# Rows and combine weights loaded during the last expert, into the block of its front buffers

## The diff under test

The front buffers of `experts` are now views into one block, `arena`, allocated outside of it. In the last expert, when the front work of all experts is done, SyncE loads the rows and the combine weights of all 32 batches into this block, two batches at a time in 16 steps, woven between its other issues. `combine` loads only `o2`, into 16 buffers without a ring, in four groups (units 0-1, 2-4, 5-9, 10-15) with a semaphore each; TensorE waits for a whole group at its first unit. VectorE writes the sums in place into the rows, and the stores go from there.

```diff
+ARENA = NB * (R * D + S)
...
+        arena = sb("arena", [P, ARENA])
+        late = [sem("late_h2"), sem("late_combT")]
...
+def late_views(arena):
+    return (arena[:, 0:NB * R * D].rearrange("p (b x) -> p b x", b=NB),
+            arena[:, NB * R * D:ARENA].rearrange("p (b s) -> p b s", b=NB))
...
-    yk = sb("yk", [P, TE, D + DB])
+    yk = front(P, 1, TE, D + DB)[:, 0]
...
+        def load_late(n):
+            b = slice(2 * n, 2 * n + 2)
+            if n == 0:
+                sp.wait_ge(s2_lo, 2 * NQ * NE)
+                sp.wait_ge(t_c, NQ * NE)
+            sp.dma_start(h2c[:, b, :], g["h2_d"].rearrange("b p r d -> p b (r d)")[:, b, :]).then_inc(g["late"][0], 16)
+            sp.dma_start(cTc[:, b, :], g["combT_d"].rearrange("b p s -> p b s")[:, b, :]).then_inc(g["late"][1], 16)
...
+                if f is None and name in ("up", "down") and i % 2 == 1 and late < NB // 2:
+                    for n in range(late, min(late + (1 if name == "up" else 3), NB // 2)):
+                        load_late(n)
+                        late = n + 1
...
-        for n in range(NP):
-            u = n % DEPTH
-            if n >= DEPTH:
-                sp.wait_ge(c_mm, n - DEPTH + 1)
-            sp.dma_start(o2[u][:, :, :, 0:D], g["o2_d"]...[n]).then_inc(s_ld[u], 16)
-            sp.dma_start(cT[u][:, :, :], g["combT_d"]...[n]).then_inc(s_ld[u], 16)
-            if n >= DEPTH:
-                sp.wait_ge(c_ev, n - DEPTH + 1)
-            sp.dma_start(h2[u]..., g["h2_d"]...[n]).then_inc(s_ld[u], 16)
+        for i, done in enumerate(s_ld):                      # LOADS = (0, 2, 5, 10, NP)
+            for n in range(LOADS[i], LOADS[i + 1]):
+                sp.dma_start(o2[:, n, :, 0:D], g["o2_d"]...[n]).then_inc(done, 16)
...
+        pe.wait_ge(g["late"][1], 16 * NP)
         for n in range(NP):
-            u = n % DEPTH
-            pe.wait_ge(s_ld[u], 48 * (n // DEPTH + 1))
+            if n in LOADS:
+                i = LOADS.index(n)
+                pe.wait_ge(s_ld[i], 16 * (LOADS[i + 1] - LOADS[i]))
...
-                    ins = v.scalar_tensor_tensor(ob[n][:, b, r, :], t[:, b, r, 0:D], rz[:, w, b, r:r + 1],
-                                                 h2[u][:, b, r, :], ALU.mult, ALU.add)
+                    row = h2[:, 2 * n + b, r, :]
+                    ins = v.scalar_tensor_tensor(row, t[:, b, r, 0:D], rz[:, w, b, r:r + 1], row, ALU.mult, ALU.add)
```

More of the change, by code:

```diff
@@ L1132, in experts, with front @@
     DB = D - P
-    yk = sb("yk", [P, TE, D + DB])
-    ykT = sb("ykT", [F, 2, TE * P])
-    mT = sb("mT", [F, 2, ROWS])
-    ws = sb("ws", [F, 2, E2 * D])
+    at = [0]
+    def front(p, *dims):
+        n = int(np.prod(dims))
+        at[0] += n
+        return g["arena"][0:p, at[0] - n:at[0]].rearrange(
+            "p (a b c) -> p a b c", b=dims[-2], c=dims[-1])
+    yk = front(P, 1, TE, D + DB)[:, 0]
+    ykT = front(F, 1, 2, TE * P)[:, 0]
+    mT = front(F, 1, 2, ROWS)[:, 0]
+    ws = front(F, 1, 2, E2 * D)[:, 0]
     sqj = sb("sqj2", [P, E2, D])
@@ L1140, in experts @@
     s_sr = sb("s_sr", [P, E2])
-    se = [sb(f"se{i}", [P, E2, D]) for i in two]
-    seT = sb("seT", [F, 2, TE, P])
+    se = [front(P, 1, E2, D)[:, 0] for i in two]
+    seT = front(F, 2, TE, P)
     lm = [sb(f"lm{i}", [P, 4, P]) for i in two]
@@ L1145, in experts @@
     md = sb("md", [P, 4])
-    exc = sb("exc", [P, TE, P])
+    exc = front(P, 1, TE, P)[:, 0]
     exd = [sb(f"exd{i}", [P, 4, P]) for i in two]
@@ L1152, in experts @@
     cmT = sb("cmT", [P, TE, P])
-    dm = sb("dm", [P, TE, P])
+    dm = front(P, 1, TE, P)[:, 0]
     sAh = sb("sAh", [P, E2, ROWS], F32R)
@@ L1189, in experts @@
     block = ctx.enter_context(nc.Block())
+    h2c, cTc = late_views(g["arena"])
+    assert at[0] == ARENA
     S2_BANKS = (2, 5, 6, 3)
@@ L1244, in load_w2 @@
             sp.dma_start(w2r[e % 2][:, :, :], g["w2"].rearrange("k e (c p) n -> k e p c n", p=P)[k, e]).then_inc(s_w2[e % 2], 16)
+        def load_late(n):
[5 more added lines that the diff above has]
+            sp.dma_start(cTc[:, b, :], g["combT_d"].rearrange("b p s -> p b s")[:, b, :]).then_inc(g["late"][1], 16)
         def run(order, k, f, more):
+            late = 0
             if k is None:
@@ L1283, in run @@
                     load_front(f + 1)
-                elif name == "back":
+                if f is None and name in ("up", "down") and i % 2 == 1 and late < NB // 2:
+                    for n in range(late, min(late + (1 if name == "up" else 3), NB // 2)):
+                        load_late(n)
+                        late = n + 1
+                if name == "back":
                     sp.wait_ge(x_ev, 1)
@@ L1805, in combine @@
     NP = NB // 2
-    DEPTH = 5
     XW = D + 1
-    o2 = [sb(f"o2b{i}", [P, 2, GQ, XW]) for i in range(DEPTH)]
-    cT = [sb(f"cTb{i}", [P, 2, S]) for i in range(DEPTH)]
-    h2 = [sb(f"h2b{i}", [P, 2, R, D]) for i in range(DEPTH)]
+    LOADS = (0, 2, 5, 10, NP)
+    o2 = sb("o2b", [P, NP, 2 * GQ, XW])
     rz = sb("rzb", [P, 4, 2, R])
[L1812 to L1816, removed]
+    h2, cT = late_views(g["arena"])
+    h2 = h2.rearrange("p b (r d) -> p b r d", r=R)
+    s_st = sem("stored")
+    s_ld = [sem(f"loaded{i}") for i in range(len(LOADS) - 1)]
+    c_mm, c_rz, c_ev = sem("tokens_mm"), sem("ones_and_rz"), sem("tokens_out")
     block = ctx.enter_context(nc.Block())
@@ L1821, in _ @@
     def _(sp):
-        for n in range(NP):
-            u = n % DEPTH
-            if n >= DEPTH:
-                sp.wait_ge(c_mm, n - DEPTH + 1)
-            sp.dma_start(o2[u][:, :, :, 0:D], g["o2_d"].rearrange("t e s b q d -> t (e s) b q d")[n]).then_inc(s_ld[u], 16)
-            sp.dma_start(cT[u][:, :, :], g["combT_d"].rearrange("(t b) p s -> t p b s", b=2)[n]).then_inc(s_ld[u], 16)
-            if n >= DEPTH:
-                sp.wait_ge(c_ev, n - DEPTH + 1)
-            sp.dma_start(h2[u][:, :, :, :].rearrange("p b r d -> p b (r d)"),
-                         g["h2_d"].rearrange("(n b) p r d -> n p b (r d)", b=2)[n]).then_inc(s_ld[u], 16)
+        for i, done in enumerate(s_ld):
+            for n in range(LOADS[i], LOADS[i + 1]):
+                sp.dma_start(o2[:, n, :, 0:D], g["o2_d"].rearrange("t e s b q d -> t (e s) (b q) d")[n]).then_inc(done, 16)
     @block.tensor
     def _(pe):
-        pe.wait_ge(s_one, 1)
+        pe.wait_ge(c_rz, 1)
+        pe.wait_ge(g["late"][1], 16 * NP)
         for n in range(NP):
-            u = n % DEPTH
-            pe.wait_ge(s_ld[u], 48 * (n // DEPTH + 1))
+            if n in LOADS:
+                i = LOADS.index(n)
+                pe.wait_ge(s_ld[i], 16 * (LOADS[i + 1] - LOADS[i]))
             if n >= 4:
@@ L1845, in _ @@
                         ins = nc.tensor.matmul(bank[2 * (n % 4) + b][32 * q:32 * q + 32, r * XW:(r + 1) * XW],
-                                               cT[u][:, b, c:c + 32], o2[u][:, b, q, :], start=True, stop=True)
+                                               cT[:, 2 * n + b, c:c + 32], o2[:, n, GQ * b + q, :], start=True, stop=True)
             ins.then_inc(c_mm, 1)
@@ L1851, in _ @@
         v = nc.vector
-        for i in range(DEPTH):
-            ins = v.memset(o2[i][:, :, :, D], 1.0)
-        ins.then_inc(s_one, 1)
+        v.memset(o2[:, :, :, D], 1.0).then_inc(c_rz, 1)
+        dve.wait_ge(g["late"][0], 16 * NP)
         for n in range(NP):
-            u, w = n % DEPTH, n % 4
+            w = n % 4
             t = pair[w][:, :].rearrange("p (b x) -> p b x", b=2)[:, :, 0:R * XW].rearrange("p b (r d) -> p b r d", r=R)
@@ L1861, in _ @@
             v.reciprocal(rz[:, w, :, :], t[:, :, :, D]).then_inc(c_rz, 1)
-            dve.wait_ge(c_rz, n + 1)
-            dve.wait_ge(s_ld[u], 48 * (n // DEPTH + 1))
+            dve.wait_ge(c_rz, n + 2)
             for b in two:
                 for r in two:
-                    ins = v.scalar_tensor_tensor(ob[n][:, b, r, :], t[:, b, r, 0:D], rz[:, w, b, r:r + 1],
-                                                 h2[u][:, b, r, :], ALU.mult, ALU.add)
+                    row = h2[:, 2 * n + b, r, :]
+                    ins = v.scalar_tensor_tensor(row, t[:, b, r, 0:D], rz[:, w, b, r:r + 1], row, ALU.mult, ALU.add)
             ins.then_inc(c_ev, 1)
@@ L1874, in _ @@
             act.dma_start(g["out"].rearrange("(n b) (p r) d -> n p b (r d)", b=2, r=R)[n],
-                          ob[n][:, :, :, :].rearrange("p b r d -> p b (r d)")).then_inc(s_st, 16)
+                          h2[:, 2 * n:2 * n + 2, :, :].rearrange("p b r d -> p b (r d)")).then_inc(s_st, 16)
         act.wait_ge(s_st, 16 * NP)
```

## What the kernel has to compute

```python
xg = xn.reshape(b, G, g, d)
comb1 = softmax(logits1.reshape(b, G, g, E1 * S1), -1)        # per token, over 8 x 16 slots
...                                                           # eight experts, one after the other
out = jnp.einsum('bGPd,bGgP->bGgd', out2.reshape(b, G, E1 * S1, d), comb1)
...
h = layernorm_attention_out                                   # (32, 256, 192), fp32
h = h + ffn(layernorm(h))
```

## Where the time went without the edit

| | |
|---|---|
| median of 3 runs | 1605.45 us (1605.35 to 1615.05) |
| the profiled execution, its own time | 1606.93 us |
| its span in the trace | 1605.2 us |
| TensorE busy over the span | 1362.6 us (85%) |
| VectorE / ScalarE / GpSimd busy | 901.6 / 699.4 / 425.3 us |
| first load of `combine` issued | 1515.58 us |
| first matmul of `combine` | 1522.74 us |
| moved by DMA over the span | 146.95 MB, mean 92 GB/s |

### Profiler output for the unedited kernel

The page is one execution under the profiler, slowest core; times in us unless marked ns, Lnnn a source line. Parts: engine busy times, 40 slices in busy tenths (PEclk is TensorE's granted clock), DMA queues, the critical chain, the costliest instruction groups (busy, mean ns, idle before and its releaser), DMA issues. The chain is left out here.

```text
span 1605.2 us, 26843 instructions
## 1 busy us (share of the span) xinstructions
PE 1362.6 (85%) x9528; PEld 1084.7 (68%) x9528; DVE 901.6 (56%) x1851; ACT 699.4 (44%) x1480; POOL 425.3 (26%) x343
## 2 busy tenths in 40 slices
PE   4389999999788874699999999999999999999544
PEld 2266666666566653678878789788788897887522
DVE  7637777777855553645547546455475465552233
ACT  5365565565234442354544435435445354342000
POOL 3504443334432221122222122221322222222000
PEclk9999999999899997899999999999999999999876
DMA  1000000000022224042522523425225243232499
GB/s 37 0 1 21 21 21 21 21 13 19 27 88 106 106 106 143 1 127 70 160 72 80 162 79 110 127 73 159 72 78 162 78 125 115 73 114 79 122 361 310
DMA packets 150887, 146.95 MB, mean 92 GB/s; under 512 B 9553, under 2 KB 145842, under 8 KB 150802
## 3 DMA queue, kind: packets, MB, share of 16 engines
q1 hardware_dynamic: 146450, 139.53, 28.9%
q10 hardware_dynamic: 4352, 6.29, 1.1%
HBM read 91.26 MB, written 41.94 MB: 83 GB/s over the span
## 5 line engine op out<-in xcount | busy, mean ns | idle before, releaser
L1771 POOL TENSOR_TENSOR x_w1l<-x_w1r,x_w1h 128x1024 fp32r<-128x1024 f32 x64 | 152.1, 2376 | 405.9 <-ACT x_w1h L1672 405.9
L1732 ACT ACTIVATE x_gl<-pair,x_b1T 128x512 f32<-128x512 f32 x128 | 88.1, 688 | 260.1 <-PE pair L1433 259.1
L1449 PE MATMUL pair<-x_w2r,x_av 128*128 128x192 f32 x1024 | 178.5, 328 | 6.9 <-DVE x_av L1602 6.3
L1449 PEld LDWEIGHTS pair<-x_w2r,x_av 128*128 128x128 f32 x1024 | 167.7, 191 | 15.2 <-DVE x_av L1602 8.0
L1602 DVE SCALAR_TENSOR_TENSOR x_av<-pair,x_b1T,x_gl 128x512 f32<-128x512 f32 x128 | 95.5, 750 | 142.4 <-ACT x_gl L1732 140.5
L1429 PE MATMUL pair<-x_sAh,x_w1h 128*128 128x512 f32 x256 | 114.6, 448 | 11.5 <-POOL x_w1l L1771 6.8
L808 DVE RECIPROCAL a_rden<-a_den 96x512 f32<-96x512 f32 x32 | 107.0, 3343 | 2.7 <-ACT a_den L949 2.7
L1430 PE MATMUL pair<-x_sAl,x_w1h 128*128 128x512 f32 x256 | 102.1, 399 | 0.0
L1431 PE MATMUL pair<-x_sAh,x_w1l 128*128 128x512 f32 x256 | 101.9, 398 | 0.0
L1433 PE MATMUL pair<-x_sB,x_w1l 128*128 128x512 f32 x256 | 101.5, 397 | 0.0
L1432 PE MATMUL pair<-x_sB,x_w1h 128*128 128x512 f32 x256 | 101.5, 396 | 0.0
(11 more groups left out here) (210 smaller groups left out, 3007.1 us busy)
## 6 DMA issues: line engine op xcount, KB each, us to landing
x_w1r<-in_L_ffn_w SPq DMA_DIRECT2D x64, 256.0 KB, 3.2
x_w1r<-in_L_ffn_w SPq DMA_DIRECT2D x128, 128.0 KB, 3.0
yn_d<-a_qp SPq DMA_DIRECT2D x16, 768.0 KB, 3.5
x_yk<-yn_d SPq DMA_DIRECT2D x16, 768.0 KB, 6.5
x_w2r<-in_L_ffn_w SPq DMA_DIRECT2D x32, 384.0 KB, 3.3
x_oS<-x_os SPq DMA_DIRECT2D x128, 96.0 KB, 2.2
o_d<-x_os SPq DMA_DIRECT2D x64, 192.0 KB, 2.0
c_o2b<-o_d SPq DMA_DIRECT2D x16, 768.0 KB, 9.2
```

The lines of the kernel that those rows point to most:

```text
L1449: ins = mm(out, av[:, (NHC * e + h) % (NHC + 2), cols], w2r[e % 2][:, h, :], start=h == 0, stop=h == NHC - 1)
L1732: f_(gl[n % 2][:, :], bank[2 + n % 2][:, :], ACT.Gelu_apprx_tanh, bias=b1T[:, c:c + 1]).then_inc(u_gl, 1)
L1771: p.tensor_tensor(w1l[j % 2][:, :, :, :].rearrange("p a c n -> p (a c n)"), w1r[j % 2][:, :, :, :].rearrange("p a c n -> p (a c n)"), w1h[ ...
```

## A guess before measuring

DMA was taken to bound the combine stage. Loads with stores take 43 us, to about 1560 with first latency; then 17 us of matmuls, 1.6 on VectorE and about 3 for the last store give 1581 us, range 1573 to 1591.

## Timing with the edit

Change in run time: -1.6%.

The kernel takes 1583.76 us (median of 4 runs, 1580.95 to 1585.53) against 1605.40 us before (4 runs beside them, 1605.15 to 1615.05). The ratio is 0.984, 95% interval 0.982 to 0.987: 1.6% faster. The profiled execution has a span of 1580.2 us; that of before had 1605.2.

The account below looks back on a forecast made before the run.

Parts of the forecast that it names:

- The combine stage is bounded by DMA: Combine stage, 1515.6 to 1605.2 us: DMA engines busy throughout its middle at 362 GB/s, TensorE busy 9.01 of 20 us.
- 10.5 MB there are 29 us at 362 GB/s: Combine stage: rows and weights, 640 KB a unit, leave it, which takes out 29 us of DMA time.
- The last expert has room, 0 to 2 us: Last expert: DMA moves only 92 GB/s, so the moved loads, adding about 175 GB/s, cost 0 to 2 us.
- The strongest rival to the forecast: Last expert: late loads on SyncE's queue delay eight weight loads by 5 us each, 1621 us; slower by over 1%: 0.03.
- a tail behind the last group of loads: End of combine: after loads end about 1560, six units' matmuls 17 us, VectorE 1.6, last store about 3: 1581 us.
- all `o2` loads issued at once: Combine stage: all o2 loads are issued at once; 12.6 MB with about 3 MB of stores take 43 us.

## Afterwards

### Why the prediction was right

**The main cause.** The kernel became faster because 10.5 MB of loads left the combine stage, which DMA bounds, for the last expert, where the DMA engines had room. With these loads put back and everything else of the change kept, the combine stage took 94.83 us instead of 66.78: the move is worth 28.05 us. The rest of the restructuring costs 94.83 - 89.62 = 5.21 us, the difference of two lengths that the traces show: six units instead of one are left when the last loads are in, so the end behind them takes 15.1 us instead of 7.1, and the last loads are in 2.9 us sooner. So 22.8 us are left of the gain, beside 21.6 us between the medians. The gain was forecast as 24 us to 1581; measured were 1583.76.

**The combine stage is bounded by DMA, and 10.5 MB there are 29 us at 362 GB/s: right.** It was 28.05 us. The waits of TensorE point the same way: it stood 50.7 us behind loads before and 35.1 after. The Trainium skill, page "DMA: Bandwidth & Descriptors", section "Specifications", gives about 358 GB/s as the share of one core at the memory. By that the 10.5 MB would be an estimated 29 us too. The rates that the traces show over long stretches, 345 to 363 GB/s, agree with it to within 4%, but in a short one (1558 to 1562 us after the change) 381 GB/s were moved, so the figure is not a hard bound for loads and stores together.

**The last expert has room, 0 to 2 us: right, it was 0.** That stage took 86.60 us with the late loads and 86.60 without. Both had a mean granted clock of 0.92 there, as had three more profiles, that of the kernel before among them, with 86.4 to 86.8 us; so single profiles leave room for some 0.4 us. The last expert's weights and shuffles landed up to 1.0 us later, and TensorE waited 5.7 us for the split weights in both. The strongest rival to the forecast was that the late loads would delay each of eight weight loads by 5 us with no slack, and the kernel would take 1621 us: by their medians the delays were a fifth of that at most, and the slack covered them.

**Part of it comes back in a tail behind the last group of loads: right in kind, with its two terms off in opposite ways.** The forecast was that the last six of the 16 units, which wait for one group of loads, leave a serial end of matmuls, VectorE and a store. The last group was forecast to be in 44 us after the first load was issued; it was in after 50.9 (1513.43 to 1564.30). Between the loads came the stores of ten units, 3.9 MB, where 3 had been put; the rate was 348 GB/s, not 362; and the landing of the last packets took about 2 us more, in which the engines moved 79 GB/s (1562 to 1564 us). The tail was forecast as 21.6 us with 2.80 us of matmuls for each of six units; it was 15.9. Only the first units ran at the low clock (0.50 of full speed, that is 1.2 GHz, from 1562 to 1567 us), after TensorE had stood idle for 10.60 us; then it rose (0.89 from 1567 on), the six took 10.47 us and not 17, and VectorE set the pace with about 1.5 us a unit. The 2.80 us were read from one unit of the kernel before, while in the same trace other units took less, down to 1.51 (the one that starts at 1531.53 us). The errors, 6.5 us and 5.7, nearly cancel. The terms add up to 1581.6, recorded as 1581, a stage of 65.4 us beside the measured 66.8: that it came out so close is luck. That a group makes the tail is shown: with a semaphore for every unit the stage took 58.4 us, and 6.1 us followed the last unit's load instead of 15.9. The forecast also had all `o2` loads issued at once. SyncE took 39 us to issue them, which cost nothing: the DMA engines were busy throughout.

**What the groups are for.** To wait for each unit's load takes 16 semaphores, to wait for four groups takes four. The Trainium skill, page "DMA: Bandwidth & Descriptors", section "Why a DMA increments its semaphore by 16 and not by 1", says that loads in flight on one semaphore can't be told apart by their counts; that is why a group can be waited for only as a whole. No run here had loads in flight that share a semaphore and are waited for one by one; what the runs show is the price of the groups, 8.4 us of this stage. The kernel that showed it made do with five new semaphores and eleven whose earlier use was over.

### What to carry to other kernels

If the last stage is bounded by DMA, what it loads that doesn't depend on the stage before can go into any earlier stretch with idle DMA, given dead buffers to hold it; the worth is bytes over the rate of the bounded stage. Then look at how the remaining loads are signalled: a coarse last group turns the end into a serial tail, so give every load a semaphore, from an earlier stage whose final counts are known if need be (8.4 us of the stage here). To make only the last groups small should go the same way, but was not tried. Where whole times scatter by more than the effect, compare the stage's length between two events of the trace; here it was 66.77 and 66.78 us in two profiled runs whose spans differ by 15. Look at the granted clock in the stage first: the last expert took 83.38 us at a mean clock of 0.96 and 86.4 to 86.8 us at 0.92 in all other profiles.

### What the runs showed of the hardware that was not expected

- Loads alone and loads with stores move at different rates at the same busy share of the DMA engines: 336 GB/s (loads of `o2` alone, 1516 to 1525 us after the change) and 345 (all three kinds of load, 1522 to 1531 us with rows and weights put back) against 361 with stores between. The kinds of load differ by little, the stores by more; what makes the difference was not tried.
- Per byte, the weights cost more than the rows: 12.76 us for 4.2 MB put back, and 28.05 - 12.76 = 15.3 us for the 6.3 MB of the rows. The end behind the last load explains about 1 us of it: it took 16.2 us with the weights put back and 15.1 with both. This is a difference of single profiles, and the rest of its cause stays open.
- The same kernel reached its last expert at 1430.05 and at 1442.02 us in two profiled runs, in which the page shows the dips of the granted clock at other places.
